# The opening of a two-layer attention kernel, rebuilt around its first x tile

**Profile.** One profiled execution on the slowest core, in us unless ns is written; L12 is line 12 of the kernel. 1 busy time (PEld: TensorE's weight loads), 2 busy tenths in 40 slices (PEclk: granted clock), 3 DMA queues, 4 the chain that ended last, 5 costly groups with the idle time before them and its releaser, 6 DMA issues.

```text
span 281.3 us, 4513 instructions
## 1 busy us (share of the span) xinstructions
PE 277.0 (98%) x1575; PEld 236.0 (84%) x1575; DVE 228.8 (81%) x422; ACT 178.2 (63%) x331; POOL 83.3 (30%) x131
## 2 busy tenths in 40 slices
PE   8999999999999999999999999999999999999995
PEld 8788888888888888887888888888888888888894
DVE  1899978798887998988887998869688687869962
ACT  3698666756856765675656847467566657566641
POOL 1878406705265055801102015410100101010000
PEclk9999999999999999999999999999999999999999
DMA  6211221110010100102010010111202121011212
GB/s 177 47 40 26 51 36 41 38 35 5 0 41 0 37 4 0 39 2 37 0 40 0 4 34 3 36 41 24 52 0 40 38 40 39 10 27 40 57 31 64
DMA packets 12613, 8.97 MB, mean 32 GB/s; under 512 B 2672, under 2 KB 11632, under 8 KB 12592
## 3 DMA queue, kind: packets, MB, share of 16 engines
q0 software_dynamic: 1680, 3.96, 6.7%
q1 hardware_dynamic: 10480, 4.66, 6.1%
q10 hardware_dynamic: 432, 0.07, 0.1%
HBM read 6.56 MB, written 2.13 MB: 31 GB/s over the span
## 4 chain that ended last, share of the span: by engine, by line
PE 98%; ACT 0%; issue 0%; DVE 0%
PE scores L982 32%; PE y L1025 31%; PE pT L1000 20%; PE aux L945 4%; PE aux L929 3%; PE aux L924 2%; PE aux L860 1%; PE scores L950 1%; PE scores L1025 1%; PE aux L854 1%; PE pT L854 0%; PE aux L917 0%; PE aux L889 0%; ACT o_tok L579 0%; PE pT L945 0%; PE y L945 0%
## 5 line engine op out<-in xcount | busy, mean ns | idle before, releaser
L806 DVE TENSOR_SCALAR_CACHE_REDUCE nscores<-scores,c_all 128x1024 f32<-128x1024 f32 x64 | 82.0, 1281 | 23.3 <-PE scores L982 22.9
L634 ACT ACTIVATE pT_hi<-pT 128x512 fp32r<-128x512 f32 x128 | 69.3, 595 | 25.3 <-PE pT L1000 24.4
L820 DVE TENSOR_TENSOR pT_lo<-pT,pT_hi 128x512 fp32r<-128x512 f32 x128 | 81.9, 682 | 2.8 <-ACT pT_hi L634 2.6
L640 ACT ACTIVATE probs<-nscores,neg_max 128x1024 f32<-128x1024 f32 x64 | 74.0, 1156 | 1.6 <-DVE nscores L806 1.4
L1000 PE MATMUL pT<-ident,probs 128*128 128x128 f32 x512 | 66.7, 273 | 0.0
L1000 PEld LDWEIGHTS pT<-ident,probs 128*128 128x128 f32 x512 | 59.0, 142 | 5.6 <-issue 0.6
L1025 PE MATMUL y<-pT_hi,v_hi 128*128 128x512 f32 (+1 forms) x128 | 54.5, 426 | 0.0
L982 PE MATMUL scores<-r_hi,q_hi 128*128 128x512 f32 x128 | 51.7, 404 | 0.0
L982 PE MATMUL scores<-r_lo,q_hi 128*128 128x512 f32 x128 | 50.7, 396 | 0.0
L982 PE MATMUL scores<-r_hi,q_lo 128*128 128x512 f32 x128 | 50.2, 394 | 0.0
L1025 PE MATMUL y<-pT_lo,v_hi 128*128 128x512 f32 (+1 forms) x128 | 49.5, 386 | 0.0
(11 more groups left out here) (161 smaller groups left out, 290.5 us busy)
## 6 DMA issues: line engine op xcount, KB each, us to landing
inv_all<-inv_rows POOLq DMA_DIRECT2D x15, 256.0 KB, 4.2
x_in<-in_x_dram SPq DMA_DIRECT2D x8, 256.0 KB, 3.2
out_dram<-o_tok SPq DMA_DIRECT2D x7, 256.0 KB, 2.4
out_dram<-o_tok SPq DMA_DIRECT2D x2, 128.0 KB, 1.8
inv_rows<-inv_sum POOLq DMA_DIRECT2D x15, 2.0 KB, 8.3
w_in<-in_L_conv_w_qkv_dram SPq DMA_DIRECT2D x1, 192.0 KB, 3.1
w_in<-in_L_conv_wq_dram ACTq DMA_DIRECT2D x1, 64.0 KB, 2.8
w_in<-in_L_conv_wk_dram SPq DMA_DIRECT2D x1, 64.0 KB, 3.0
```

The source lines that it names most:

```text
L634: nc.scalar.activation(pT_hi[g % 2][:, PER * half:PER * (half + 1), P * q:P * (q + 1)], pT[half][:], ACT.Copy).then_inc(pT_hi_ready[half], 1)
L640: nc.scalar.activation(probs[n % PBUFS][:], nscores[n % 2][:], ACT.Exp, scale=-1.0, bias=neg_max[:, n:n + 1], accum_out=row_sum[:, n:n + 1 ...
L806: nc.vector.tensor_scalar(nscores[n % 2][:], scores[n % 2][:], c_all[:, n:n + 1], None, ALU.subtract, ALU.min, accum_out=neg_max[:, n:n + ...
L820: nc.vector.tensor_tensor(pT_lo[g % 2][:, rows, cols], pT[half][:], pT_hi[g % 2][:, rows, cols].bitcast(F32), ALU.subtract).then_inc(pT_lo ...
```

**Starting point.**

| what | value |
|---|---|
| median of 3 runs | 282.75 us (282.43 to 283.01) |
| the profiled execution, its own time | 283.09 us |
| its span in the trace | 281.3 us |
| TensorE matmuls (PE), busy | 277.0 us (98%) |
| VectorE (DVE), busy | 228.8 us (81%) |
| ScalarE (ACT), busy | 178.2 us (63%) |
| GpSimd (POOL), busy | 83.3 us (30%) |
| chain that ended last | PE 98% |

**Reference program.**

```python
def _L0_conv_ref(x, t, wq, bq, wk, bk, wv, bv, wp, bp):
    q = jnp.einsum('bhwc,cd->bhwd', x, wq) + bq
    k = jnp.einsum('bhwc,cd->bhwd', x, wk) + bk
    v = jnp.einsum('bhwc,cd->bhwd', x, wv) + bv
    attn = jnp.einsum('bhwc,bHWc->bhwHW', q, k) * c ** (-0.5)
    attn = jax.nn.softmax(attn.reshape(b, h, w, h * w), axis=-1)
    o = jnp.einsum('bhwHW,bHWc->bhwc', attn, v)
    return jnp.einsum('bhwc,cd->bhwd', o, wp) + bp + x

def _L1_conv_ref(x, gamma, beta, w_qkv, b_qkv, scale, w_out, b_out):
    h = group_norm(x, gamma, beta)
    q, v, k = jnp.split(h @ w_qkv + b_qkv, 3, axis=-1)
    attn = jax.nn.softmax(scale * jnp.einsum('bnc,bmc->bnm', q, k), axis=-1)
    return jnp.einsum('bnm,bmc->bnc', attn, v) @ w_out + b_out + x
```

**Modification.** The load of wk goes ahead of the load of the first half of x, and bq is loaded into a column beside the transposed wq. Seven zero products ahead of `wT` become six, and two more come ahead of `M` and two ahead of the first `xT`. The transpose of the first half of x is split into tile 0 and tiles 1 to 3, with banks of their own. One product `f` and one product `u` replace the three of `u`. Query part 2 moves from the opening into slot 0, behind the scores of tile 0, and query part 1 moves behind it, into the bank `y` that part 2 also uses; DVE reads part 1 at the end of slot 2. The row term of tile 0 is made by itself, that of tiles 1 to 3 follows in slot 0, and that of tiles 4 to 7 is summed in slot 3 where it was in slot 1. The order of the six score products changes for tiles 0 and 1.

```diff
-    WARM_UP = 7
+    WARM_UP = {("wT", 0, 0): 6, ("M", 0, 0): 2, ("xT", 0, 0): 2}
...
-    for i, use in enumerate([("wT", 0, 0), ("xT", 0, 0), ("M", 0, 0), ("xT", 0, 1), ("u", 0, 0), ("q", 0, 0),
-                              ("q", 0, 2)]):
+    for i, use in enumerate([("wT", 0, 0), ("M", 0, 0), ("f", 0, 0), ("xT", 0, 0), ("xT", 0, 2), ("q", 0, 0),
+                              ("xT", 0, 1), ("u", 0, 0)]):
         put(-1, i, *use)
+    put(0, 0, "q", 0, 2)
...
-        put(at, 0, "q", s, 1)
+        put(at, int(first), "q", s, 1)
...
-    bank_of |= {("xT", 0, 0): "pT0", ("xT", 0, 1): "pT1", ("M", 0, 0): "y", ("u", 0, 0): "scores1", ("q", 0, 1): "pT0",
-                ("q", 0, 2): "y"}
+    bank_of |= {("o", len(groups) - 2, 0): "scores1", ("xT", 0, 0): "scores0", ("xT", 0, 2): "pT0", ("xT", 0, 1): "pT1", ("M", 0, 0): "y", ("f", 0, 0): "scores1",
+                ("u", 0, 0): "scores1", ("q", 0, 1): "y"}
...
-                    if b == 0 and c == 0:
-                        sp.dma_start(w_in[0][:, 1, :], wk).then_inc(k_in, 16)
-
+
+            sp.dma_start(w_in[0][:, 1, :], wk).then_inc(k_in, 16)
             load_image(0)
...
             for c in range(CHUNKS):
                 nc.gpsimd.tensor_copy(dots[c][:, :, P], u0[:, P:P + 1].broadcast_to([P, PER])).then_inc(const_ready, 1)
-                row_products(0, c)
+                if c == 0:
+                    row_products(0, 0, 0, 1)
+                row_products(0, c, c == 0)
...
-            for i, b in enumerate((bq, bk)):
-                act.dma_start(b_in[0][:, i:i + 1], column(b)).then_inc(qk_bias_in, 16)
+            act.dma_start(wqkT[0][:, 0, P:P + 1], column(bq)).then_inc(q_bias_in, 16)
+            act.dma_start(b_in[0][:, 1:2], column(bk)).then_inc(qk_bias_in, 16)
...
-                    nc.scalar.activation(fb0[:], row[:, P + 1:P + 2], ACT.Copy, scale=-factor).then_inc(fb_ready, 1)
...
+                elif kind == "f":
+                    dve.wait_ge(aux_ready, u + 1)
+                    nc.vector.tensor_scalar(fb0[:], row[:, 0:1], -factor, None, ALU.mult).then_inc(freed(use)[0], 1)
...
-            for use in (("wT", 0, 0), ("M", 0, 0), ("xT", 0, 0), ("xT", 0, 1), ("q", 0, 0), ("q", 0, 2)):
+            for use in (("wT", 0, 0), ("M", 0, 0), ("f", 0, 0), ("xT", 0, 0), ("xT", 0, 2), ("q", 0, 0), ("xT", 0, 1)):
                 read_aux(use, first_uses[use])
-            sum_products(0, 0)
+            sum_products(0, 0, 0, 1)
...
-                if n == 1:
+                if n == 0:
+                    sum_products(0, 0, 1)
+                if n == 2:
+                    read_aux(("q", 0, 1), aux_number["q", 0, 1])
+                if n == 3:
                     sum_products(0, 1)
...
                 for use, u in uses(n, 1):
-                    read_aux(use, u)
+                    if use != ("q", 0, 1):
+                        read_aux(use, u)
...
+                elif kind == "f":
+                    pe.wait_ge(q_bias_in, 16)
+                    last = nc.tensor.matmul(row[:, 0:1], wqkT[0][:, 1, :P], wqkT[0][:, 0, P:P + 1], start=True, stop=True)
                 elif kind == "u":
                     pe.wait_ge(bk_rows_ready, 1)
-                    nc.tensor.matmul(tiles[:, 0, :], bk_rows[:], wqkT[0][:, 0, :P], start=True, stop=True)
-                    nc.tensor.matmul(tiles[:, 1, 0:1], bk_rows[:], b_in[0][:, WQ[0]:WQ[0] + 1], start=True, stop=True)
-                    last = nc.tensor.matmul(tiles[:, 1, 1:2], wqkT[0][:, 1, :P], b_in[0][:, WQ[0]:WQ[0] + 1],
-                                            start=True, stop=True)
+                    last = nc.tensor.matmul(row[:, :P + 1], bk_rows[:], wqkT[0][:, 0, :P + 1], start=True, stop=True)
...
                     if n == 1:
                         pe.wait_ge(*freed(("u", 0, 0)))
-                        pe.wait_ge(fb_ready, 1)
-                        pe.wait_ge(*freed(("q", 0, 2)))
+                        pe.wait_ge(aux_hi, hi_number["q", 0, 2] + 1)
...
                     if n == 0:
-                        order = [(0, hi_hi), (0, hi_lo), (1, hi_hi), (1, hi_lo), (0, lo_hi), (1, lo_hi)]
+                        order = [(0, hi_hi), (0, hi_lo), (1, hi_hi), (0, lo_hi), (1, lo_hi), (1, hi_lo)]
+                        pe.wait_ge(*freed(("xT", 0, 0)))
+                        pe.wait_ge(aux_hi, hi_number["q", 0, 0] + 1)
+                    elif n == 1:
+                        order = [(0, hi_hi), (0, hi_lo), (1, hi_hi), (1, hi_lo), (0, lo_hi), (1, lo_hi)]
...
+                        elif n == 1 and term is lo_hi:
+                            pe.wait_ge(*freed(("q", 0, 2)))
```

More of the change, by code:

```diff
@@ L168, in two_layers_of_attention, with part_cols @@
     bank_of = dict.fromkeys(aux_number, "aux")
-    bank_of |= {("xT", 0, 0): "pT0", ("xT", 0, 1): "pT1", ("M", 0, 0): "y", ("u", 0, 0): "scores1", ("q", 0, 1): "pT0",
-                ("q", 0, 2): "y"}
+    bank_of |= {("o", len(groups) - 2, 0): "scores1", ("xT", 0, 0): "scores0", ("xT", 0, 2): "pT0", ("xT", 0, 1): "pT1", ("M", 0, 0): "y", ("f", 0, 0): "scores1",
+                ("u", 0, 0): "scores1", ("q", 0, 1): "y"}
     in_bank = {name: [aux_at[k] for k in aux_order if bank_of[aux_at[k]] == name] for name in bank_of.values()}
-    def q_cols(s, c):
+    def part_cols(s, c):
         if s == 0 and c != 1:
@@ L263, in two_layers_of_attention @@
                  "y": y[:].rearrange("p (a b) -> p a b", b=P),
+                 "scores0": scores[0][:, COLS:].rearrange("p (a b) -> p a b", b=P),
                  "scores1": scores[1][:, :COLS].rearrange("p (a b) -> p a b", b=P)}
@@ L286, in two_layers_of_attention @@
         qk_bias_in = sem("qk_bias_in")
+        q_bias_in = sem("q_bias_in")
         vp_in = sem("vp_in")
@@ L349, in keys_ready @@
                 return [(x_lo_ready, (s - 1) * CHUNKS + c + 1)]
-            return [(aux_hi, hi_number["xT", 0, c] + 1), freed(("xT", 0, c))]
+            part = c if c else 2
+            return [(aux_hi, hi_number["xT", 0, part] + 1), freed(("xT", 0, part))]
         def row_terms(n):
             s, i = n // TILES, n % TILES
-            return s * CHUNKS + i // PER + 1 if s < B else B * CHUNKS + (s - B) * V_PARTS + i // 3 + 1
+            if n == 0:
+                return 1
+            return 1 + (s * CHUNKS + i // PER + 1 if s < B else B * CHUNKS + (s - B) * V_PARTS + i // 3 + 1)
         def span(g):
@@ L384, in load_image @@
                     if b >= 2:
-                        sp.wait_ge(*freed(("xT", b - 2, c)))
+                        sp.wait_ge(*freed(("xT", b - 2, 2 if b == 2 and c == 0 else c)))
                         sp.wait_ge(v_lo_ready, (b - 2) * CHUNKS + c + 1)
-                        sp.wait_ge(dots_ready, (b - 2) * CHUNKS + c + 1)
+                        sp.wait_ge(dots_ready, (b - 2) * CHUNKS + c + 2)
                     sp.dma_start(x_in[b % 2][:, rows, :], x_tok[b, :, rows, :]).then_inc(x_ready[b][c], 16)
-                    if b == 0 and c == 0:
-                        sp.dma_start(w_in[0][:, 1, :], wk).then_inc(k_in, 16)
+            sp.dma_start(w_in[0][:, 1, :], wk).then_inc(k_in, 16)
             load_image(0)
@@ L428, in _, with row_products @@
             POOL_STEPS = 4 * NEWTON_STEPS + 2
-            def row_products(s, c):
+            def row_products(s, c, a=0, b=PER):
                 if s:
-                    pool.wait_ge(c_ready, (s - 1) * CHUNKS + c + 1)
+                    pool.wait_ge(c_ready, (s - 1) * CHUNKS + c + 2)
                 pool.wait_ge(x_ready[s][c], 16)
-                nc.gpsimd.tensor_tensor(dots[c][:, :, :P], x_in[s % 2][:, PER * c:PER * (c + 1), :],
-                                        u0[:, None, :P].broadcast_to([P, PER, P]), ALU.mult).then_inc(dots_ready, 1)
+                nc.gpsimd.tensor_tensor(dots[c][:, a:b, :P], x_in[s % 2][:, PER * c + a:PER * c + b, :],
+                                        u0[:, None, :P].broadcast_to([P, b - a, P]), ALU.mult).then_inc(dots_ready, 1)
             pool.wait_ge(ident_ready, 1)
-            pool.wait_ge(qk_bias_in, 16 * 2)
+            pool.wait_ge(qk_bias_in, 16)
             nc.gpsimd.tensor_scalar(bk_rows[:], ident[:], 0.0, b_in[0][:, WK[0]:WK[0] + 1], ALU.mult, ALU.add
@@ L459, in _ @@
                 cols = slice(c * COLS, (c + 1) * COLS)
-                pool.wait_ge(*freed(("xT", 0, c)))
+                pool.wait_ge(*keys_ready(0, c)[1])
                 nc.gpsimd.tensor_tensor(r[0][:, cols], r_hi[0][:, cols].bitcast(F32), r_lo[0][:, cols].bitcast(F32),
@@ L562, in evacuate @@
                 tiles, row = bank(use)
-                if kind in ("mean", "var", "bias", "bias2", "z", "M") or use == ("wT", 0, 0):
+                if kind in ("mean", "var", "bias", "bias2", "z", "M", "f") or use == ("wT", 0, 0):
                     return
                 if kind == "q":
-                    cols = q_cols(s, c)
+                    cols = part_cols(s, c)
                     row = row[:, :cols.stop - cols.start]
@@ L570, in evacuate @@
                     if s == 0:
```

(40 more changed lines are left out.)

**Effect.** The edit cost 0.82% of the run time.

The changed kernel takes 285.03 us (median of 5, 284.67 to 285.36) where the kernel before takes 282.71 (median of 5, 282.41 to 283.01): a ratio of 1.0082, 95% interval 1.0068 to 1.0096. It is slower by 2.3 us. The profiled execution took 284.73 us, with a span of 282.9 us (before: 283.09 and 281.3). These two are only 1.64 us apart: the one before lies at the upper end of that kernel's executions, the one after near the lower end of its own. The traces account for the 1.64; where the rest of the 2.3 lies they do not show.

What follows compares the result with a forecast made beforehand. The prediction took TensorE, busy 98% of the span, to bound the kernel. Scores of tile 1 starting 1.7 us later plus 0.4 us for VectorE behind them gave +2.1 us: 284.8 us, range 283.3 to 286.0.

Steps and rivals of the forecast that it cites:

- The opening on TensorE: Up to the first minimum: wk first starts weight transposes half a microsecond earlier; tile 0's minimum near 9.75 us instead of 10.45.
- The collision in bank y: Ahead of tile 1's scores: part 1 waits until VectorE has read part 2 from y; scores near 12.4 us, 1.7 later.
- VectorE behind it: From tile 1's scores to the value products: VectorE is tight, its late low parts and row sum delay TensorE's transposes, 0.4 us.
- The strongest way to the other side: At the first minimum: starting as early as 8.2 us, it would put tile 1's scores at 10.9 and the time at 282.5.

**Why the number held and its main reason did not.**

The prediction said 284.8 us; measured were 285.03, 2.3 us over before. Of its three steps the first came out, the second did not happen, and the third had the right mechanism at less than a third of its size. The two errors nearly cancelled, so the number held by luck.

**The opening on TensorE.** It said that loading wk first lets the weight transposes start half a microsecond earlier, that the zero products ahead of M and of x eat most of that, and that the minimum of tile 0 starts near 9.75 us instead of 10.45. The weight transposes started at 3.62 us instead of 4.36, the four zero products took 0.85 + 0.55 us of the chain, and the minimum started at 9.82. The start came out, though the two zero products ahead of M cost little: they ran while VectorE copied the transposed weights (4.51 to 4.93 us), and without them M's first product started at 4.98 us instead of 5.12. In the profiles of two more kernels with this opening, in which only later jobs of VectorE were moved, the minimum started at 10.12 and 9.72, so the gain differs from profile to profile.

**The collision in bank y, 1.7 us: the step that failed.** It said that query part 1 goes into bank y while part 2 still holds it, so that TensorE idles until VectorE has read part 2, and the scores of tile 1 start near 12.4 us. But the diff also takes the entry of part 2 out of the table of banks, so part 2 falls back to the common bank `aux`; that part 2 also uses `y`, as the description of the change has it, is wrong. The trace shows part 2 in `aux` at 9.73 and part 1 in `y` right behind it at 10.26. The scores of tile 1 started at 11.02, 0.32 later than before; their weight load had waited 0.5 us for ScalarE's high part of part 2, the products only 0.06. So the 1.7 us of this step measured 0.32. The start of these scores was also the wrong yardstick: it came 0.32 us late, the first value product 1.75. The prediction took TensorE to run without a gap from the first scores on, but in the kernel before its weight loads already waited 0.6 us in all ahead of the transposes of the probabilities.

**VectorE behind it, 0.4 us: the mis-sized step.** It said that VectorE is the tight engine until the value products begin, and that the late low part of query part 1 and the late row sum cost 0.4 us there. The mechanism was right, and it is the main cause of the outcome: two jobs of VectorE, the low part of query part 1 (0.74 us) and the row sum of tiles 4 to 7 (0.67), were put off to slots 2 and 3, where VectorE sets the pace. From the minimum of tile 2 to that of tile 4 it took 6.64 us instead of 5.29, so the term of 0.4 us measured 1.35. The other 0.42 us are TensorE's: the scores of tiles 1 and 2 come late behind two query parts, VectorE stands idle for 1.14 us ahead of the minima of tiles 1 and 2, and the second of them starts 0.42 late although the first tile's was 0.63 early. Together the minimum of tile 4 was 1.77 later; the transposes of tile 3 waited 1.4 us, and the first value product started 1.75 later than before. (The two profiled executions are 1.64 us apart, the medians 2.3; what makes the rest is not shown.) Nothing of that was made up later: the scores of tile 14 were still 1.76 late.

The runs bear the cause out from both sides. With the order of the query parts and of VectorE's jobs put back as before, and loads, zero products, split transpose and new products kept, the kernel took 283.20 us against 283.00: the loss fell from 0.82% to 0.12%, and the minima of tiles 0 and 4 were 9.01 us apart (8.96 before, 11.36 in the changed kernel). And in the kernel before the change, the row sum of tiles 4 to 7 alone, 0.67 us of VectorE, taken from slot 1 to slot 3, cost 0.8 us (283.62 against 282.84). With the two late jobs put back into the idle time the kernel took 284.33 us, with the row sum alone 284.45, so that idle time holds only one of them; with the sum alone back, the stretch from the minimum of tile 2 to that of tile 4 fell from 6.64 to 5.90 us. TensorE's order of the query parts was never changed by itself, so the split into 1.35 and 0.42 us rests on the traces.

The Trainium skill's page "Perfetto Trace Analysis", section "Optimization Strategy", says that a kernel can have several regimes and that the most contended engine changes between them. The trace agrees: TensorE is busy 98% of the span and VectorE 81%, but from 14.5 to 23 us the chain of waits runs mostly through VectorE.

The strongest way to the other side, a first minimum at 8.2 us with a time of 282.5, did not come about: the row term of tile 0 was ready at 9.69 us and its scores ended at 9.73.

**What to carry to other kernels.**

Bringing the first tile forward is worth nothing if the work taken out of its way, or put off for it, lands where an engine sets the pace: count the jobs of that engine between two landmarks, before and after, rather than the start of the first tile. VectorE took its jobs in the program's order in all these timelines: in the kernel before, the row sum of 0.67 us delayed the minimum behind it by under 0.2 us in slot 1, where VectorE would have been idle (14.12 against 13.96 without it), and cost 0.8 us of the kernel in slot 3, although VectorE is busy only 81% of the whole span. And before pricing a conflict over a buffer, read where every user of it is after the change, the removed lines of the table too.

**What the runs showed of the hardware that was not expected.**

TensorE starts at half its rate, and the moment at which the rate rises differs between profiles of kernels whose products are the same up to there: the two zero products ahead of the first x transpose took 0.55 us of the chain in the profile of the changed kernel, and 0.96 in that of the kernel with only the query parts put back. The granted clock reads 1.00 in all these stretches, so the level (1.2 or 2.4 GHz) is read from the durations: 0.21 or 0.11 us for one transpose.

Zero products that fill a wait can be worth their place. With VectorE's jobs in the order of before, and without the four behind the weight transposes, TensorE stood idle for 0.5 us ahead of M, and its products were still at half rate at 8.8 us (0.87 us for four transposes); seven of twelve executions took 284.0 to 284.4 us and five 282.6 to 283.0. With them, TensorE working on through that wait, eleven executions of the otherwise same kernel lay between 282.87 and 283.78. The profile is one of the seven; that a late rise is what parts the two groups is likely but not shown. Four of the five lie below the fastest of the eleven, so the zero products are not a gain in every execution.

The Trainium skill's page "TensorE: Matmul & The Clock Gate", section "What's actually happening", says that TensorE starts at the lower of two levels and that the number of products that run there differs from run to run. The profiles agree: from 4.26 us on the two zero products ahead of M took 0.63 us in the timeline of the kernel with the row sum back and 1.05 in that of the changed kernel, which multiplies the same up to there; in the kernel without the four zero products the rise came only after 8.8 us.
